# TensorE's program of the edge stage: 54 turns written out in place of a loop of one turn

## The diff under test

TensorE no longer calls `single_turns`, but writes out all 54 turns with the turn's number as a plain integer. The other engines' programs stay as they are: ScalarE keeps its loop of one turn, SyncE and VectorE theirs of three turns.

```diff
@@ -1237,7 +1237,8 @@
                 at = rows_of(0, q)
                 for j in range(4):
                     expand(0, q, j, at[j])
-            single_turns(pe, turn)
+            for i in range(TURNS + 2):
+                turn(i)
 
         @block.vector
         def _(dve):
```

## The computation

```python
scores = einsum('ehd,ehd->eh', q[edge_dst], k[edge_src]) / sqrt(32)
m      = segment_max(scores, edge_dst)
ex     = exp(scores - m[edge_dst])
denom  = segment_sum(ex, edge_dst)
agg    = segment_sum(ex[:, :, None] * v[edge_src], edge_dst)
attn   = agg / (denom[:, :, None] + 1e-09)
```

## Where the time went without the edit

| what | value |
|---|---|
| time, median of 3 runs | 1880.38 us (1880.2 to 1881.49) |
| profiled execution, span | 2215.2 us |
| TensorE matmul busy | 1811.0 us, 82% |
| VectorE busy | 1382.6 us, 62% |
| ScalarE busy | 1089.6 us, 49% |
| GpSimd busy | 993.6 us, 45% |
| mean granted TensorE clock | 0.899 |
| instruction queues (q8 and q14) | 81 packets, 0.89 MB |

### One profiled run, no edit

One profiled execution on the slowest core, in us unless ns is written; L12 is line 12 of the kernel. 1 busy time (PEld: TensorE's weight loads), 2 busy tenths in 40 slices (PEclk: granted clock), 3 DMA queues, 4 the chain that ended last, 5 costly groups with the idle time before them and its releaser, 6 DMA issues. The chain is left out here.

```text
span 2215.2 us, 34794 instructions
## 1 busy us (share of the span) xinstructions
PE 1811.0 (82%) x6863; PEld 1123.4 (51%) x6864; DVE 1382.6 (62%) x2648; ACT 1089.6 (49%) x2759; POOL 993.6 (45%) x1104
## 2 busy tenths in 40 slices
PE   7999954888788887887887887888788889945997
PEld 3444423555454554554554554555454548833665
DVE  5755435666766776676676666667666767973111
ACT  3444422555555554554555555555555558962221
POOL 3111243555555555555555555555555504422442
PEclk9999977888988999988888899889899899977999
DMA  7555673666666666666666566666666607961110
GB/s 243 188 187 193 209 218 111 180 183 181 194 170 188 186 190 188 187 180 182 178 188 189 168 184 192 182 175 193 180 186 190 180 26 198 242 182 36 57 57 28
DMA packets 215275, 374.91 MB, mean 169 GB/s; under 512 B 33761, under 2 KB 139466, under 8 KB 215162
## 3 DMA queue, kind: packets, MB, share of 16 engines
q0 software_dynamic: 70592, 232.25, 36.6%
q1 hardware_dynamic: 140522, 139.01, 21.1%
q10 hardware_dynamic: 4080, 2.76, 0.4%
HBM read 311.06 MB, written 63.65 MB: 169 GB/s over the span
## 5 line engine op out<-in xcount | busy, mean ns | idle before, releaser
L967 POOL DMA_INDIRECT arena<-kv_rows,source x816 | 784.7, 962 | 700.2 <-PE PACC L1116 463.6
L1096 PE MATMUL PQ<-block_rows,arena 128*128 x1664 | 579.2, 442 | 99.2 <-DVE arena L1254 38.2
L1017 ACT ACTIVATE block_rows<-PACC x832 | 319.9, 385 | 668.7 <-PE PACC L1116 246.0
L1110 PE MATMUL PACC<-arena 128*128 (+1 forms) x1664 | 626.0, 461 | 19.1 <-DVE PACC L1328 8.0
L1096 PEld LDWEIGHTS PQ<-block_rows,arena 128*128 128x128 f32 x1664 | 336.1, 217 | 184.9 <-issue 129.2
L1268 DVE TENSOR_TENSOR arena<-arena,PSM 128x1056 f32<-128x1056 f32 x208 | 259.2, 1247 | 112.8 <-remote 79.7
L1116 PEld LDWEIGHTS PACC<-arena 1*128 1x128 bf16 x832 | 76.1, 92 | 480.8 <-issue 480.8
L1110 PEld LDWEIGHTS PACC<-arena 128*128 128x128 f32 x1664 | 280.8, 207 | 62.6 <-issue 44.7
L1254 DVE TENSOR_TENSOR arena<-PQ,arena 128x1024 f32<-128x1024 f32 x208 | 254.1, 1222 | 53.0 <-issue 24.6
L1116 PE MATMUL PACC<-arena 1*128 1x1 bf16 x832 | 144.0, 173 | 167.0 <-ACT block_rows L1017 152.7
L520 PE MATMUL PP<-w_project,arena 128*128 128x512 f32 x588 | 264.9, 600 | 3.6 <-DVE arena L682 3.6
(11 more groups left out here) (267 smaller groups left out, 2050.1 us busy)
## 6 DMA issues: line engine op xcount, KB each, us to landing
arena<-rel_rows SPq DMA_DIRECT2D x104, 256.0 KB
arena<-kv_rows,source POOLq DMA_INDIRECT x832
kv_rows<-arena SPq DMA_DIRECT2D x49, 260.0 KB
w_project<-chunk_tables SPq DMA_DIRECT2D x52, 132.0 KB
xn_rows<-arena SPq DMA_DIRECT2D x49, 128.5 KB
xn_rows<-arena SPq DMA_DIRECT2D x49, 128.0 KB, 1.9
mix_v_rows<-arena SPq DMA_DIRECT2D x49, 128.0 KB
mix_k_rows<-arena SPq DMA_DIRECT2D x49, 128.0 KB
```

The source lines that it names most:

```text
L967: nc.gpsimd.indirect_dma_start(out=RING[:, u * GROUP + j, :], out_offset=None, in_=m.kv_d[:, :], in_offset=bass.IndirectOffsetOnAxis(ap=m. ...
L1017: nc.scalar.activation(m.QA[:, ds(w // 4, AW)], PA[:, ds(bank(w % 4), AW)], ACT.Copy).then_inc(shut, 1)
L1096: ins = nc.tensor.matmul(PQ[:, q % 2, j * D:(j + 1) * D], OHT[:, q // 2, 4 * (q % 2) + j, :], m.QA[:, ds(start, D)], start=True, stop=True)
L1110: nc.tensor.matmul(PA[:, ds(bank(v % 4), AW)], OH[:, q // 2, 4 * (q % 2) + j, :], m.arena[:, ds(place + (4 * q + j) * KVW + D, AW)], start ...
```

## Forecast, written ahead of the run

The prediction took TensorE as the edge stage's busiest engine, with ScalarE's emptying of the banks its one large wait. About a third of the 38 us gap, 12 us, came off: 1880 - 12 = 1868 us, range 1838 to 1896.

## Measured

The edit hardly moved the run time (+0.35%).

The written-out kernel takes 1888.36 us (median of 20 runs, 1881.26 to 1896.59), the kernel before 1881.02 us (20 runs, 1877.18 to 1887.07): slower by 7.3 us, a ratio of 1.0035 with a 95% interval of 1.0025 to 1.0045.

What follows compares the result with a forecast made beforehand.

Steps and rivals of the forecast that it cites:

- the removed work: Edge stage, TensorE: 43 backward jumps and register arithmetic of waits and ring offsets go, worth 0.3 us a turn, 12 us.
- the gap under VectorE: Start of a turn: TensorE idle 0.88 us in both forms; it may hide the loop's cost, ceiling 38 us.
- register arithmetic hides behind the matmuls: TensorE's edge-stage turns: register arithmetic was taken as hidden, as matmuls run without gaps between stalls; no time given.
- The change touches neither the matmuls nor that handshake: Edge stage: matmuls and TensorE's waits for ScalarE's emptying of the banks, 116.8 us in 43 waits, were taken as untouched.
- The rival named: Straight code fetched late beside the gathers: half a microsecond in each of 43 turns, 21 us, 1901 us; slower by over 0.2%: 0.22.
- ScalarE's 116.8 us as TensorE's one large wait: Edge stage: TensorE's waits for ScalarE's emptying of the banks, 43 waits, against 24.0 us for VectorE and 11.9 for issue.

## Review

### Why the prediction was wrong

Main cause: writing the turns out does save TensorE about 7 us, and costs 14.4 us more through a load that was already only just in time. In the old kernel that load, the edge positions for ScalarE's one-hot matrices, cost 5.5 us (1881.0 us against 1875.5 us with the load issued earlier); in the written-out kernel it cost 20.0 us (1888.4 against 1868.4). With the load issued earlier in both, the change is a gain of 7.1 us in place of the measured loss of 7.3 us. A loop of three turns, which fetches nothing, lost 17.0 us to the same load (1880.6 against 1863.6 us), so most of such a price can come without any fetch.

The forecast was a gain of 12 us, to 1868 us. The measured 1888.4 us lie inside the stated range of 1838 to 1896 us, but on the other side of the old time.

Point by point:

- That the removed work is worth about 0.3 us a turn, 12 us in all (43 turns make 12.9), was near in size, by luck: a turn without stalls shrinks from 22.40 to 22.22 us, and with the late load out of the way the kernel gains 7.1 us. But the prediction looked for it in the backward jump, in the gap under VectorE, and that is not where it was. The jump takes 0.223 us (median of 43), runs under matmuls, and in a loop of three turns with the load early the turns that hold a jump (22.15 us) were no longer than those without (22.18 us).
- That register arithmetic hides behind the matmuls failed. In the loop the first matmul on PACC of a turn waits until its ring offset has been worked out in registers: it starts 0.32 us after the matmul before it, and 0.11 us written out. A loop of three turns, where the ring offsets are constants and only the waits stay in registers, has turns without stalls of 22.14 to 22.20 us. The old profile already showed this, in the rows right behind those compared, in a written-out turn and in a loop pass:

```profile
469.89 0.27 PE L1160 MATMUL PSM<-ident,w_project 128*128 128x128 f32 x1
470.00 0.61 PE L1110 MATMUL PACC<-arena 128*128 128x264 f32 x2
...
925.10 0.27 PE L1160 MATMUL PSM<-ident,w_project 128*128 128x128 f32 x1
925.36 0.71 PE L1110 MATMUL PACC<-arena 128*128 x2
```

- The step that failed, and made the change a loss, is "The change touches neither the matmuls nor that handshake", the one with ScalarE's emptying of the banks: the other engines were held fixed, and the sum was TensorE's part alone. A shorter turn moves what its partners need and when. In the old kernel ScalarE is ready for the load 4.68 us after its issue, in the new one 4.45 us (medians of 42), and it lands after 4.81 and 4.96 us, some loads after more than 6. ScalarE makes up about 1 us, and what exceeds that stalls TensorE. Between 400 and 1400 us of the run, TensorE's waits for ScalarE went from 0.8 to 9.1 us. The loop of three turns shows that no fetch is needed for this: it fetched nothing, stalled 6.7 us, and ended level with the old kernel at 1880.6 us.
- The rival named was that the straight code must be fetched and comes late to TensorE, 0.5 us in each turn. The fetch is there, 40 blocks of 16 KB more, and it can have a price: a loop with a body of 21 turns, which is fetched, took 9 to 11 us longer than the loop of three, which is not, with the same instructions in a turn; 4.5 us of that stood at its one jump back. But in the written-out kernel TensorE never waited for instructions between 400 and 1400 us. More of the loads that ScalarE waits for took over 6.0 us where code was fetched: 7 of 42 written out and 8 in the body of 21, against 0 and 2 in the loops of one and three turns. That a block lengthens them is not shown: of the 7 four have a block beginning in the microsecond before their issue or before they landed, of the 8 one.
- The clock stood in no term of the sum, and it is part of the price. In the body of 21 turns it fell to half as a wait of 2.24 us for ScalarE ended, and that turn took 27.46 us against 22.11 us for the one before it. Of the 20 timed runs of the written-out kernel the nine with a mean granted clock of 0.975 or 0.976 took 1885.0 us on average, the eleven with 0.972 to 0.974 took 1890.9 us. Where in these runs the clock fell is not on record.
- The reading of the old profile failed too, without carrying the sum: ScalarE's 116.8 us as TensorE's one large wait belonged to an execution of 2215.2 us; one of 1877.7 us has 0.8 us there between 400 and 1400 us. A profile whose span is 18% over the timed median should not have carried a statement on what bounds the stage.

What stays open: how the fetch costs time in the body of 21 turns, and what part it has in the 7.7 us by which the written-out kernel is above the loop of three. With the load early that distance is 4.8 us; 3.3 us of it lie in the turns, where the written-out form starts 0.11 us later behind VectorE; that its waits are encoded in another way is read from the traces, and no run changed it alone.

The Trainium skill, in "Runtime: NRT & Kernel Launch", section "Instruction fetch mechanics", says that instructions come in 16 KiB blocks through a DMA queue of the sequencer's own, that TensorE holds 128 KiB of them, and that a taken branch whose target is no longer held waits for a fetch. The traces agree: blocks of 16 KB, none fetched while bodies of one and three turns were repeated, and 4.5 us of idle TensorE at the jump back over 21 turns.

### What to carry to other kernels

Before an engine is sped up in a pipelined loop, look for the load that its partners use the moment it lands: here one with no slack turned a gain of 7.1 us into a loss of 7.3 us, and issuing it ahead of two other loads of the same queue was worth 20.0 us. A loop body of three turns, in which the ring offsets are constants, gave more here than writing out, with nothing to fetch (1863.6 us against 1868.4 us with the early load). Before a cost is put down to a loop's jump, compare the turns with and without one, and the rows right behind the start of a turn. And lay a profile's span beside the timed median before reading its waits.

### What the runs showed of the hardware

A backward jump of TensorE's sequencer took 0.223 us, while ScalarE's in the same kernel took 0.045 us (medians of 43 each); under running matmuls TensorE's lengthened no turn (22.15 us with it, 22.18 us without, in the loop of three turns with the early load). A body of 21 turns paid 4.5 us of idle TensorE for one jump back. In that kernel the granted clock fell from 2.4 to 1.2 GHz as a wait of TensorE of 2.24 us ended, and the 92 matmuls of that turn took 23.4 us against 20.3 us in the turn before. The load of edge positions landed after about 5.0 us where it was issued among four other loads within 3 us, and after about 4.0 us where it was issued alone (medians of the landings in the traces of the written-out kernel and of the same with the early load).
